# Output projection: one f32 product against three f16 products of scaled parts

### Which function is being tuned?

```python
w = softmax(where(mask, scores, -inf))
v = einsum('bhsl,hld->bhsd', c, Wuv)
oh = einsum('bhst,bhtd->bhsd', w, v)
oh = einsum('bhsd,hed->bhse', oh, Wo_h)
o = oh.transpose(0, 2, 1, 3).reshape(B, S, E)
out = o @ Wo.T + bo                      # the output projection
x = x + layernorm(out)                   # then the FFN on layernorm(x)
```

### Which lines change?

The projection's operands become f16 pairs, high part and low part. Wo transposed goes to an f32 buffer first (`wo_f32`); its largest absolute value is found (VectorE reductions, a PE transpose, a PE broadcast), it is scaled to a bound of 16384 and split, high part by ScalarE, low part by VectorE, in attention slots. A bound of the values scales the attention result, through the constant `wsum` in the place of the ones that sum the probabilities. Each quad's result goes through one f32 buffer O32 (`copied`, `scaled`); ScalarE then casts it into the high part (`outputs_high`) and POOL subtracts to make the low part (`outputs_low`), which stands behind the low parts of `x2` in POOL's order. `project` does high times high, high times low and low times high; `y` multiplies the sum back. The x2 transposes of tiles 0 to 5 move from 14 to 17 slots behind the start of their tile, and their copy from 15 to 18.

```diff
-        WoT = sb("WoT", [P, GROUPS, EMB], f32)
+        WoT = sb("WoT", [P, 2, GROUPS, EMB], f16)
+        O32 = w_e2[:, 0:SEQ]
-        OT = sb("OT", [P, QUADS, SEQ], f32)
+        OT = sb("OT", [P, QUADS, SEQ_TILES, 2, P], f16)
...
# POOL
-                pool.tensor_tensor(OT[:, n, :], OT[:, n, :], RA[:, :], ALU.mult).then_inc(o_scaled, 1)
+                pool.tensor_tensor(O32[:, :], O32[:, :], RA[:, :], ALU.mult).then_inc(o_scaled, 1)
+            def outputs_low(n):
+                pool.wait_ge(o_high, n + 1)
+                pool.tensor_tensor(OT[:, n, :, 1, :], by_tile(O32), OT[:, n, :, 0, :], ALU.subtract).then_inc(o_low, 1)
...
                 mixing(slot, [(5, y_scale), (9, x1_scale), (12, x2_low)])
+                n = due(slot, EVAC_AT + 5)
+                if n is not None:
+                    outputs_low(n)
                 feeding(slot, [(4, fused_low)])
...
# ScalarE
-                act.activation(WoT[:, k, :], bank(7), ACT.Copy).then_inc(setup_act, 1)
+                act.activation(wo_f32[:, k, :], bank(7), ACT.Copy).then_inc(setup_act, 1)
+            def output_weights_high(k):
+                act.wait_ge(setup_dve, nth(SETUP_DVE, "woscale"))
+                act.activation(WoT[:, 0, k, :], wo_f32[:, k, :], ACT.Copy, scale=unscale[:, 2:3]).then_inc(setup_act, 1)
             def copied(n):
                 act.wait_ge(c_done, n + 1)
-                act.activation(OT[:, n, :], bank(4), ACT.Copy).then_inc(o_copied, 1)
+                wait(act, o_low, n)
+                act.activation(O32[:, :], bank(4), ACT.Copy).then_inc(o_copied, 1)
+            def outputs_high(n):
+                act.wait_ge(o_scaled, n + 1)
+                act.activation(OT[:, n, :, 0, :], by_tile(O32), ACT.Copy).then_inc(o_high, 1)
...
-                mixing(slot, [(6, y_norm), (11, x2_high), (15, lambda t: x2_T(t) if t < 7 else None), (19, since(7, x2_T))])
+                n = due(slot, EVAC_AT + 4)
+                if n is not None:
+                    outputs_high(n)
+                k, rest = divmod(slot - SPLIT_AT, ASLOTS)
+                if rest == 0 and 0 <= k < GROUPS:
+                    output_weights_high(k)
+                mixing(slot, [(6, y_norm), (11, x2_high), (15, lambda t: x2_T(t) if t == 6 else None),
+                              (18, lambda t: x2_T(t) if t < 6 else None), (19, since(7, x2_T))])
...
# VectorE
+                    dve.wait_ge(setup_pe, nth(SETUP_PE, "valuebound"))
+                    link(dve.tensor_reduce(unscale[:, 0:1], bank(3), AX.X, ALU.max))
+                    link(dve.tensor_scalar(unscale[:, 0:1], unscale[:, 0:1], 1e-30, LATENT_MAX / VALUE_BOUND,
+                                           ALU.max, ALU.mult))
+                    dve.tensor_scalar(wsum[:, :], ones[:, 0:HD], unscale[:, 0:1], None, ALU.mult).then_inc(setup_dve, 1)
+            def output_weight_peak(k, low):
+                dve.wait_ge(setup_act, nth(SETUP_ACT, f"woT{k}"))
+                at = 24 + k if low else 20 + k
+                dve.tensor_reduce(scratch[:, at:at + 1], wo_f32[:, k, :], AX.X, ALU.min if low else ALU.max)
+            def output_weights_low(k):
+                dve.wait_ge(setup_act, nth(SETUP_ACT, f"wohigh{k}"))
+                dve.scalar_tensor_tensor(WoT[:, 1, k, :], wo_f32[:, k, :], unscale[:, 2:3], WoT[:, 0, k, :],
+                                         ALU.mult, ALU.subtract).then_inc(setup_dve, 1)
-                dve.tensor_tensor(o_y[:, t % 2, :], bank(6), bo_all[:, :], ALU.add)\
+                dve.scalar_tensor_tensor(o_y[:, t % 2, :], bank(6), unscale[:, 3:4], bo_all[:, :], ALU.mult, ALU.add)\
                     .then_inc(o_y_raw, 1)
+                for low, at in ((False, PEAK_AT), (True, PEAK_AT + 3)):
+                    k, rest = divmod(slot - at, ASLOTS)
+                    if rest == 0 and 0 <= k < GROUPS:
+                        output_weight_peak(k, low)
...
# TensorE
+                    pe.matmul(bank(3), ones[:, :], absU, start=True, stop=True).then_inc(setup_pe, 1)
-                        stationary = V[:, SEQ_TILES * b + t, GH * g + a, :] if part == 0 else ones[:, 0:HD]
+                        stationary = V[:, SEQ_TILES * b + t, GH * g + a, :] if part == 0 else wsum[:, :]
             def project(t, g):
-                    pe.wait_ge(o_scaled, GROUPS * (b + 1))
+                    pe.wait_ge(o_low, GROUPS * (b + 1))
-                last = pe.matmul(bank(6), OT[:, GROUPS * b + g, P * s:P * s + P], WoT[:, g, :],
-                                 start=(g == 0), stop=(g == GROUPS - 1))
+                for i, (part, weights) in enumerate(((0, 0), (0, 1), (1, 0))):
+                    last = pe.matmul(bank(6), OT[:, GROUPS * b + g, s, part, :], WoT[:, weights, g, :],
+                                     start=(g == 0 and i == 0), stop=(g == GROUPS - 1 and i == 2))
-                             [(14, lambda t: x2_transposes(t) if t < 7 else None), (17, since(7, x2_transposes))])
+                             [(14, lambda t: x2_transposes(t) if t == 6 else None),
+                              (17, lambda t: x2_transposes(t) if t < 6 else None), (17, since(7, x2_transposes))])
```

More of the change, by code:

```diff
@@ L39 @@
 KEY_BOUND = 256.0
+VALUE_BOUND = 16384.0
+WO_BOUND = 16384.0
 LATENT_MAX = 11.5
@@ L50 @@
 SETUP_PE = ["mean", "vecT", "wuvT", "bdoT", "U", "G", "wukT", "bdqT", "N", "A", "fuseT",
[L51 to L54, removed]
+            "keybound", "M", "keybias", "fuseall", "vb", "valuebound", "woT0", "woT1", "woT2", "woT3", "bo",
+            "wopeakT", "wopeakall"]
+SETUP_DVE = ["ones", "bdzero", "Wc", "vecT", "gU", "absU", "fusemax", "N", "wukT", "bdqT", "absA", "gA", "fusered",
+             "bounds", "bA", "M", "bU", "keybias", "fusebound", "vb", "valuebound", "wopeak", "wopeakred", "woscale",
+             "wolow0", "wolow1", "wolow2", "wolow3"]
+SETUP_ACT = ["wuvT", "bdoT", "G", "N", "woT0", "woT1", "woT2", "woT3", "bo", "wohigh0", "wohigh1", "wohigh2", "wohigh3"]
 def nth(order, name):
@@ L100 @@
 WO_AT, BO_AT = 0, 11
+PEAK_AT, PEAK_ROW_AT, PEAK_ALL_AT, SPLIT_AT = 15, 55, 66, 70
 DOWN_AT = FEED_AT + 2 * ITILES
@@ L174, in block_kernel @@
         GMN = sb("GMN", [P, GROUPS, 3, P], f32)
-        WoT = sb("WoT", [P, GROUPS, EMB], f32)
+        WoT = sb("WoT", [P, 2, GROUPS, EMB], f16)
+        wsum = sb("wsum", [P, HD], f32)
+        unscale = sb("unscale", [P, 4], f32)
         bo_all = sb("bo_all", [P, EMB], f32)
@@ L219, in block_kernel @@
         vec_rows = carve(REG_P, 7680, [P])
-        gA, bA, absA, gU, bU = (carve(OT, EMB * n, [EMB]) for n in range(5))
+        gA, bA, absA, gU, bU, absU = (carve(OT, EMB * n, [EMB]) for n in range(6))
+        wo_f32 = carve(OT, 12 * EMB, [GROUPS, EMB])
         p_prod = carve(REG_W, 0, [EMB])
@@ L236, in block_kernel @@
         x1 = carve(V, 0, [TILES, EMB])
-        x2T = flat(OT).bitcast(f16).rearrange("p (q s h c) -> p q s h c", s=SEQ_TILES, h=2, c=P)
+        x2T = flat(OT).rearrange("p (q s h c) -> p q s h c", s=SEQ_TILES, h=2, c=P)
         w_gu = REG_W[:, 0:2 * GROUPS * INTER].rearrange("p (m k n) -> p m k n", m=2, k=GROUPS)
@@ L244, in block_kernel @@
         w_dn = [carve(t, at, [ITILES // 2, EMB], f16) for t, at in ((REG_P, 8192), (STK, 3072))]
-        f_out = WoT[:, :, :]
+        f_out = carve(WoT, 0, [GROUPS, EMB])
         w_p1 = carve(STK, 0, [2, 2, WCOLS])
@@ L270, in by_head, with by_tile @@
             return ap.rearrange("p (h c) -> p h c", c=HD)
+        def by_tile(ap):
+            return ap[:, :].rearrange("p (s c) -> p s c", c=P)
         def q_stack(n):
@@ L337, in block_kernel @@
         o_scaled = sem("o_scaled")
+        o_high = sem("o_high")
+        o_low = sem("o_low")
         o_x_in = [sem(f"o_x_in{n}") for n in range(2)]
@@ L1039, in _ @@
             dve.tensor_tensor(by_head(gU), by_head(bank(0)), across(g), ALU.mult).then_inc(setup_dve, 1)
+            dve.wait_ge(setup_dve, nth(SETUP_DVE, "gU"))
+            absolute(absU, gU).then_inc(setup_dve, 1)
             link(dve.tensor_tensor(scratch[:, 0:16], vec[:, 32:48], vec[:, 48:64], ALU.mult))
@@ L1120, in leftovers, with output_weight_peaks, output_weight_peak_row, output_weight_scale @@
                     dve.tensor_scalar(sdown[:, :], sdown[:, :], scratch[:, 18:19], None, ALU.mult)
+            def output_weight_peak(k, low):
+                dve.wait_ge(setup_act, nth(SETUP_ACT, f"woT{k}"))
+                at = 24 + k if low else 20 + k
+                dve.tensor_reduce(scratch[:, at:at + 1], wo_f32[:, k, :], AX.X, ALU.min if low else ALU.max)
+            def output_weight_peaks():
+                link(dve.scalar_tensor_tensor(scratch[:, 28:32], scratch[:, 24:28], -1.0, scratch[:, 20:24],
+                                              ALU.mult, ALU.max))
+                dve.tensor_reduce(scratch[:, 32:33], scratch[:, 28:32], AX.X, ALU.max).then_inc(setup_dve, 1)
+            def output_weight_peak_row():
+                dve.wait_ge(setup_pe, nth(SETUP_PE, "wopeakT"))
```

(48 more changed lines are left out.)

### Where does the old version spend its time?

How to read it: one execution, slowest core, us unless ns; L and a number is a source line. 1 busy time by engine, 2 the same in 40 slices (tenths; PEclk the granted TensorE clock), 3 DMA queues, 4 the chain that set the end, 5 groups by cost and what they waited for, 6 DMA issues and landing times.

```text
span 677.8 us, 12577 instructions
## 1 busy us (share of the span) xinstructions
PE 635.9 (94%) x4618; PEld 383.3 (57%) x4618; DVE 440.8 (65%) x868; ACT 353.7 (52%) x582; POOL 361.6 (53%) x456
## 2 busy tenths in 40 slices
PE   7769989999999999989999999999999999999995
PEld 6646455555544444334444444578846885488842
DVE  4978777666777888865565567566674667466622
ACT  3554666666655655555344442367623773267610
POOL 5785567776674555554355545977532343224321
PEclk9999999999999999989999999999999999999999
DMA  9454334333233333443115100000001000000001
GB/s 226 110 141 122 106 100 122 88 80 79 80 97 96 84 90 81 126 133 102 32 31 141 32 0 1 38 26 1 1 17 48 1 1 1 32 32 1 1 16 46
DMA packets 55644, 43.44 MB, mean 64 GB/s; under 512 B 31200, under 2 KB 45600, under 8 KB 55584
## 3 DMA queue, kind: packets, MB, share of 16 engines
q1 hardware_dynamic: 51072, 36.19, 19.3%
q0 software_dynamic: 3232, 6.29, 3.2%
q10 hardware_dynamic: 1280, 0.16, 0.2%
HBM read 26.77 MB, written 12.71 MB: 58 GB/s over the span
## 4 chain that ended last, share of the span: by engine, by line
PE 72%; DVE 12%; POOL 5%; issue 5%; ACT 5%; DMA 1%; SPq 0%; POOLq 0%; ACTq 0%; DVEq 0%
PE PS L1668 20%; PE PS L1718 11%; PE PS L1534 10%; PE PS L1546 7%; PE PS L1567 7%; PE PS L1489 4%; DVE rowmax L1129 3%; PE PS L1406 3%; PE PS L1507 2%; DVE REG_W L1056 1%; PE PS L1491 1%; ACT REG_P L805 1%; PE PS L1510 1%; PE PS L1558 1%; PE PS L1435 1%
## 5 line engine op out<-in xcount | busy, mean ns | idle before, releaser
L805 ACT ACTIVATE REG_P<-PS,kscale 128x512 f32<-128x512 f32 x160 | 107.1, 690 | 88.5 <-PE PS L1507 52.8
L1129 DVE TENSOR_REDUCE rowmax<-PS 128x1 f32<-128x512 f32 (+3 forms) x176 | 108.7, 632 | 62.8 <-PE PS L1491 62.5
L1668 PE MATMUL PS<-OT,REG_W 128*128 128x256 f16 x1152 | 132.1, 273 | 1.6 <-ACT STK L906 1.2
L1668 PEld LDWEIGHTS PS<-OT,REG_W 128*128 128x128 f16 x1152 | 112.0, 98 | 18.2 <-issue 2.5
L577 POOL TENSOR_SCALAR_AFFINE_SELECT REG_P<-REG_P 128x256 f32<-128x256 f32 (+1 forms) x160 | 59.7, 378 | 74.3 <-ACT REG_P L805 73.7
L1489 PE MATMUL PS<-STK 96*128 96x512 f16 (+3 forms) x256 | 64.6, 304 | 6.2 <-DVE rowmax L1129 4.4
L1546 PE MATMUL PS<-WoT,OT 128*128 128x512 f32 x128 | 64.9, 601 | 1.0 <-DVE REG_W L1072 0.6
L1567 PE MATMUL PS<-OT,REG_W 128*128 128x512 f16 x256 | 59.5, 379 | 0.0
L1718 PE MATMUL PS<-REG_P 128*128 128x512 f16 x192 | 57.1, 379 | 0.4 <-POOL REG_P L715 0.4
L1718 PE MATMUL PS<-STK,REG_P 128*128 128x512 f16 x192 | 57.1, 379 | 0.0
L710 POOL TENSOR_TENSOR REG_P<-w_e,REG_P 128x512 f16<-128x512 f32 x24 | 27.8, 1158 | 45.9 <-ACT REG_P L937 45.9
(11 more groups left out here) (189 smaller groups left out, 1248.5 us busy)
## 6 DMA issues: line engine op xcount, KB each, us to landing
REG_W<-in_L_attn_x SPq DMA_DIRECT2D x32, 256.0 KB, 2.9
STK<-SX SPq DMA_DIRECT2D x48, 128.0 KB, 3.0
STK<-SK SPq DMA_DIRECT2D x48, 128.0 KB, 3.4
SX<-REG_W SPq DMA_DIRECT2D x16, 256.0 KB, 3.3
SK<-REG_W SPq DMA_DIRECT2D x16, 256.0 KB, 2.3
out_x<-WoT SPq DMA_DIRECT2D x16, 256.0 KB, 2.0
REG_W<-in_L_ffn_w_gate POOLq DMA_DIRECT2D x4, 512.0 KB, 3.4
REG_W<-in_L_ffn_w_up POOLq DMA_DIRECT2D x4, 512.0 KB, 3.5
```

The lines of the kernel that those rows point to most:

```text
L805: act.activation(prob[:, n % 2, k, :], bank(2 + v % 2), ACT.Exp, scale=kscale[:, 2:3])\
L1129: dve.tensor_reduce(rowmax[:, n % 2, heads[0]:heads[-1] + 1, s], PS[:, u % 2, 0:len(heads) * w].rearrange("p (i c) -> p i c", c=w), AX.X, ...
L1668: last = pe.matmul(dst[:, m, :].rearrange("p (s t) -> p s t", t=P), w(m, kk), xs(kk, part), start=(start and m + kk + part == 0), stop=(m ...
```

### What were the times without the change?

| | |
|---|---|
| time, median of 3 (lowest, highest) | 680.3 us (679.56, 680.72) |
| the profiled execution: time, span | 679.52 us, 677.8 us |
| granted TensorE clock, mean | 0.993 |
| PE busy | 635.9 us, 94% |
| PE weight loads busy | 383.3 us, 57% |
| VectorE (DVE) busy | 440.8 us, 65% |
| POOL busy | 361.6 us, 53% |
| ScalarE (ACT) busy | 353.7 us, 52% |

### What did the forecast say?

TensorE was taken to set the time, fully late (320 to 360 us) and partly during attention. From 680, less 9 returned by the projection, plus 2 for added work: 673 us, 8 times in 10 between 666 and 680.

### What happened to the run time?

New time over old: 1.0091, so slower.

The kernel after takes 686.4 us (684.35 to 687.62 in 4 runs) against 680.3 (679.56 to 680.72 in 4 runs): ratio 1.0091, 95% interval 1.0071 to 1.0111. It is slower. The profiled execution took 684.35 us, its span is 682.6 us and its mean granted clock 0.981, against 0.993 before; in its four runs the clock is 0.979 to 0.982.

What follows compares the result with a forecast made beforehand.

Steps and rivals of the forecast that it cites:

- The gain that it counted on: Output projection on PE: three f16 products replace one f32 matmul, saving 0.15 to 0.20 us times 64; 9 us returned.
- The shares that it gave to early and late tiles: Projection: nine late tiles return about 6.5 us almost whole; seven early tiles, 5 us removed, return about 2.5.
- the charge of 2 us for the added work: Queues of ScalarE, POOL and VectorE that feed PE: ScalarE may stand at the new cast, delaying the next exponential; 2 us.
- these engines have room: ScalarE, POOL and VectorE can take the added 10 us of casts, 20 of subtractions and about 10 of weight work.
- The stated way to the other side: All 16 quads: cast waits about 1 us for POOL's scaling, PE for exponentials; 687 us, or about 682; slower 0.11.
- 4 us to the weight work: Weight peaks and splits during attention, within the slower case: they add 4 us of its +20.

Runs made afterwards that it cites:

- the run of 697.06 us: Kernel before with both the split of Wo and the quads' casts and subtractions added, nothing of them read: its slowest run, 697.06 us, left out of the ratio 1.0177.

### Why was the prediction wrong?

The prediction was 673 us, faster, and the kernel became slower, 686.4 against 680.3 us. The gain that it counted on came. Against it stood 9.3 us of longer waits and work where it allowed 2, and a lower clock of TensorE, for which it had no term.

**The main cause.** The split of the transposed output weights into two f16 parts put a VectorE subtraction, four times, ahead of a row maximum for which TensorE stands, and did so in the slot in which POOL makes the low part of a quad (four heads of one batch) and ScalarE is late by the quad's cast. In the trace VectorE waits 0.58 us for the weights' cast, then subtracts for 1.52 us in three of the four cases, and TensorE waits 1.0 to 2.25 us. Its waits for row maxima in these four quads rose from 1.3 to 7.4 us. With that subtraction alone moved three slots later they are 0.8 us, the four quads are 3.9 us shorter (low clock left out), and the kernel took 676.5 us, ratio 0.9943 to the kernel before where the change had 1.0091. The rest of these 10 us goes with a higher clock: the six runs with the subtraction moved are at 0.984 to 0.993, the four of the changed kernel at 0.979 to 0.982, and the 0.008 between their means is, as an estimate, 5.4 us of 680.

**The gain was right in its sum.** It said: an f32 group of the projection holds TensorE for 0.85 us, three f16 products for 0.65 to 0.70; 9 us come back. Late in the projection a tile of four groups went from 10.8 to 9.9 us, 0.21 us a group, just over its upper end. Between 216 us and the second part of the FFN the lateness fell from 16.1 to 4.7 us; 1.7 of these 11.4 are a stretch of low clock that only the kernel before had there, which leaves 9.7. The Trainium skill, "FP8 and Floating Point Precision" (TensorE Precision Notes), gives f32 as four passes through the array; the trace agrees, as four passes in 0.85 us are 0.21 each, and three of them replace four. The shares that it gave to early and late tiles came out otherwise, and their errors cancel, which is luck: it expected 2.5 us back from tiles 0 to 6 and 6.5 from the others. By the start of tile 6's `y` (307.1 us before, 317.0 after) 4.5 had come back, and 5.2 behind it.

**The step that failed is the charge of 2 us for the added work.** It weighed engines by their room ("these engines have room"), and they had: VectorE is busy 12.6 of 18.5 us in the worst quad. But the added work was priced by its durations and not by its place in each queue. Taken apart, by the quads' lengths and the clock in each, the 16.1 us lost by 216 us are: 7.1 in the four quads with a piece of the split and 3.4 of low clock in them; 1.3 in the three quads before, where the peaks of Wo are found; 0.9 ahead of these, with 3.4 of low clock. So the added work cost 9.3 us where 2 were charged. With the scales made constant, so that value bound and peaks are gone, the three quads are back at the lengths of before and the kernel takes 678.8 us, 1.1% under the change; with the later subtraction as well it takes 673.3.

**The stated way to the other side was wrong in its mechanism.** Its figure, 687 us, lies beside the measured 686.4 by luck. It put the risk on the cast of each quad, which waits for POOL's scaling and holds up the exponentials in all 16 quads. The 16 quads' casts and subtractions added alone to the kernel before gave 680.9 us against 680.95, ratio 0.9997 (0.9969 to 1.0024). It also gave 4 us to the weight work, and that was the term to look at.

**The parts meet; they don't add.** Added to the kernel before, the split alone costs 2.9 us (ratio 1.0042), the quads' casts and subtractions nothing, both together 12 us (ratio 1.0177), 7 of them in the one run at a mean clock of 0.993. Where they meet, VectorE waits 0.58 us for the weights' cast and subtracts for 1.52 in the place of 0.93, some 1.2 us a quad in three of the four; low clock left out, the four quads are 5.9 us longer than before where the split alone made 3.2. The same subtraction of VectorE took 0.74 us beside POOL's power of 128x16 elements, 0.93 where it began 0.8 us into another POOL subtraction, and 1.52 where it began 0.18 us into POOL's 1.15 us subtraction of 128x512. In the first quad it began 0.29 us ahead of POOL's and took 0.88 us, and POOL's took 1.60. The Trainium skill, "GPSIMD Engine Reference" (Specifications), says that POOL shares its SBUF interfaces with VectorE and contends with VectorE instructions that have two SBUF inputs; this subtraction is one, and the trace agrees.

**The clock was left out.** The prediction had no term for it. In the profiled executions array time lost to the lower level of 1.2 GHz, ahead of the last output, is 3.4 us before and 10.2 after, 1.7 of them while TensorE's next matmuls waited for VectorE in any case. The 5.1 us between 3.4 and 8.5 are as much as the whole difference of the two executions, 4.8 us (679.52 and 684.35): without the clock the added work, 9.3 us, and the gain, 9.7, cancel. The times agree with this: the one run of the unchanged kernel at a mean clock of 0.980 took 686.5 us, and the changed kernel at 0.979 to 0.982 took 684.4 to 687.6. The clock is not independent of the waits. The stretches at 155 and 209 us follow waits of TensorE of 1.0 and 2.25 us for a late row maximum. Over all profiled executions, six of the twelve quads in which the split and a quad's cast and subtraction meet in one slot hold such a stretch (three of eight, with the run of 697.06 us left out); of the same four quads in the other five kernels, twenty in all, one does, at 205 us with the subtraction moved. So such a wait seems to make a stretch likelier, and it is not its only occasion. Those ahead of 60 us, 5.1 us in the changed kernel and 1.7 before, are not explained. No run of the changed kernel came at the higher clock, so its time there was not measured, and how much of the lower clock the waits bring about stays open.

**Open.** The x2 transposes three slots later were not tried alone; the projection's gain came with them, and that is all that is known. How the 1.1% that the constant scales give divide between clock and work is open too: of the 5.6 us between the profiled executions 1.7 are a missing stretch of low clock in the four quads, and 2.4 come ahead of the first quad's copy at the same loss of array time there.

### What carries over to other kernels?

Work added to an engine with room costs by what stands behind it in that engine's queue. Look for the instruction of the bounding engine that waits on this queue, and put the added piece where the queue itself waits: here VectorE waits 2.7 to 2.9 us for TensorE once in every quad of the kernel before. A move of three slots to there cut TensorE's waits for row maxima in the four quads from 7.4 to 0.8 us and was worth 10 us in all (ratio 0.9943 where it had been 1.0091).

Look also at what the other engines have in the same slot. Two additions that cost 2.9 and 0 us alone cost 12 together, and 7 in the one run at a high clock. VectorE's and POOL's subtractions ran side by side, and the weights' cast, for which VectorE waits, stood behind the quad's; the rest goes with the low clock.

A saving on TensorE can be taken back by the clock: here the lower level cost 5.1 us more than before, as much as the whole loss, and waits of 1.0 and 2.25 us were each followed by such a stretch. Compare the mean clock of all runs before the durations.

### What did the runs show of the hardware?

- A VectorE scalar_tensor_tensor of 128x512 with two SBUF inputs takes 0.74 us, and 1.52 us, twice that, where it begins some 0.2 us into a POOL tensor_tensor of the same size (nine times in three kernels). Where it began 0.29 us ahead of POOL's, it took 0.88 us and POOL's 1.60 instead of 1.15: here the one that began later was lengthened more.
- The clock of a single-core kernel whose TensorE is busy 94% of the span falls for stretches that cost 1.7 us of array time each, or two or three times that, and in part at other places in the profile of each kernel. In 27 runs of the unchanged kernel the time went from 678.0 us at a mean clock of 0.995 to 686.5 at 0.980.
- A wait and a fall of the clock are not one to one: of the four waits of 1.0, 1.64, 1.64 and 2.25 us for a late row maximum, the first and the last were followed by the low clock, the two in the middle were not. With the split and the quads' work added to the kernel before, the stretches came at the waits of 0.95, 1.64 and 2.25 us.
